# A GNN kernel: the out-direction pass streams the adjacency past the feature planes, out-degrees are counted from units in the ring, and the passes take groups of eight blocks

## What was changed

Pass 3 is written like the other passes: XB's planes are the weights and up to 500 columns of a_dram stream past them, the sums go through ScalarE, and a per-node factor RO (one over the out-degree, or over one where that is zero) multiplies the product afterwards. The out-degrees no longer come from a column of ones. In passes 0, 1 and 2 GpSimd (chunks 0, 2 and 4, one chunk in each pass) and ScalarE (chunk 1 in pass 0, chunk 3 in pass 1) read each matrix unit of their chunk out of the ring and add it up; VectorE makes RO of these sums before pass 3. A chunk's slots are loaded again only when the counting engine has read them as well. Groups have eight blocks (seven groups to a pass, the last of two blocks): two units of four blocks to each of the five chunks, so a group fills the ring's ten slots, and each weight load of XB is followed by a matmul for either unit. The layout of a_dram stays one of four blocks.

```diff
-QG = 4
+QG = 8
+UQ = 4
 CH = 5
 HC = NB // CH
 NGF = NB // QG
 NGA = NGF + 1
-UC = QG * HC * PITCH // 2
+NU = NB // UQ + 1
+UC = UQ * HC * PITCH // 2
...
-    a_dram = nc.dram_tensor("a_dram", (NGA, P, NB, QG * PITCH // 2), BF16).ap()
+    a_dram = nc.dram_tensor("a_dram", (NU, P, NB, UQ * PITCH // 2), BF16).ap()
...
+        READER = {(0, 0): red_pool, (1, 2): red_pool, (2, 4): red_pool, (0, 1): red_act, (1, 3): red_act}
+
+        def halves_of(n):
+
+            return [(u, min(UQ, n - UQ * u)) for u in range(-(-n // UQ))]
+
+        def sums_of(par, n):
+
+            if n <= UQ:
+                return PS[:, 2 * par:2 * par + 1, 0:n * BN]
+            return PS[:, 2 * par:2 * par + 2, 0:UQ * BN]
...
-            def sums_in(g, n, par):
-
-                S = group_sums(par)[0:BN, 0:n, :]
-                e.wait_ge(unit_used, CH * (NGA * 3 + g + 1))
-                settled(e)
-                step(e.tensor_scalar(AC[:, 0, 0:n], S[:, :, 2 * D], 1.0 / CSC, 1.0, ALU.mult, ALU.max))
-                step(e.tensor_scalar(AC[:, 0, 0:n], AC[:, 0, 0:n], XSC * CSC, None, ALU.mult))
-                step(e.reciprocal(AC[:, 1, 0:n], AC[:, 0, 0:n]))
-                inv = AC[:, 1, 0:n].unsqueeze(2).to_broadcast([BN, n, D])
-                step(e.tensor_tensor(AL[:, 0:n, :], S[:, :, D:2 * D], inv, ALU.mult), False)
-                step(e.tensor_tensor(MO[:, 0:n, :], S[:, :, 0:D], inv, ALU.mult))
-                mark(mor, e.tensor_tensor(MO[:, 0:n, :], MO[:, 0:n, :], AL[:, 0:n, :], ALU.add))
-
             def finish(p, g, n):
...
                 grp = group(g, n)
-                own = PS[0:BN, 5, QG * D:(QG + n) * D].rearrange("p (q d) -> p q d", d=D)
-                agg = PS[0:BN, 5, 0:n * D].rearrange("p (q d) -> p q d", d=D)
+                own = PS[0:BN, 5, 0:n * D].rearrange("p (q d) -> p q d", d=D)
+                agg = PS[0:BN, 6, 0:n * D].rearrange("p (q d) -> p q d", d=D)
                 z, u = Z[:, 0:n, :], U[:, 0:n, :]
-                inv = RC[:, grp].unsqueeze(2).to_broadcast([BN, n, D])
+                inv = (RO if p == 3 else RC)[:, grp].unsqueeze(2).to_broadcast([BN, n, D])
                 e.wait_ge(o_ready, NGA * p + g + 1)
                 if p == 2:
                     mark(ot, e.tensor_tensor(HS[:, grp, :], agg, inv, ALU.mult))
                     return
                 add = bias[0:BN, {0: 0, 1: 1, 3: 2, 4: 5}[p], :].unsqueeze(1).to_broadcast([BN, n, D])
                 if p == 3:
-                    mark(ot, e.tensor_tensor(z, own, add, ALU.add))
+                    step(e.tensor_tensor(z, own, add, ALU.add), False)
+                    mark(ot, e.tensor_tensor(u, agg, inv, ALU.mult))
                     step(e.tensor_tensor(z, z, HS[:, grp, :], ALU.add))
+                    step(e.tensor_tensor(z, z, u, ALU.add))
                 elif p == 4:
                     step(e.tensor_tensor(z, own, add, ALU.add))
                     mark(ot, e.tensor_tensor(z, agg, z, ALU.add))
...
+            def out_degrees():
+
+
+                e.wait_ge(red_pool, 3 * NGA)
+                e.wait_ge(red_act, 2 * NGA)
+                done = Steps(0)
+                e.tensor_reduce(RO[:, :], od_sum[:, :, :], AX, ALU.add).then_inc(od_step, 1)
+                e.wait_ge(od_step, done.mark())
+                for k, c in enumerate((1, 3)):
+                    e.tensor_reduce(RO[:, HC * c:HC * (c + 1)], od_act[:, 0:NU, HC * k:HC * (k + 1)].rearrange("p u h -> p h u"),
+                                    AX, ALU.add).then_inc(od_step, 1)
+                    e.wait_ge(od_step, done.mark())
+                e.tensor_scalar(RO[:, :], RO[:, :], 1.0 / CSC, 1.0, ALU.mult, ALU.max).then_inc(od_step, 1)
+                e.wait_ge(od_step, done.mark())
+                e.reciprocal(RO[:, :], RO[:, :]).then_inc(od_step, 1)
+                e.wait_ge(od_step, done.mark())
+
+            GROW = {0: (4, 0, 1, 1, 0), 1: (3 + QG + 3, 1, 1, 1, 0), 2: (0, 0, 1, 0, 0),
+                    3: (4 + QG + 3, 1, 1, 1, 0), 4: (2 + QG + 1, 1, 1, 0, 1)}
...
+            def out_counts(p, c, g, n, first):
+
+
+                for u, m in halves_of(n):
+                    s = 2 * c + u
+                    e.wait_ge(unit_in[s], 16 * ((NGA * p + g if u == 0 else NGF * p + g) + 1))
+                    settled(e)
+                    got = at_unit[0:BN, s, :, :, 0:BN]
+                    to = od_sum[:, HC * c:HC * (c + 1), :]
+                    if m == UQ:
+                        e.tensor_tensor(od_two[:, :, :, :], got[:, 0:2], got[:, 2:4], ALU.add).then_inc(pool_step, 1)
+                    else:
+                        e.tensor_copy(od_two[:, :, :, :], got[:, 0:2]).then_inc(pool_step, 1)
+                    e.wait_ge(pool_step, pool.mark())
+                    settled(e)
+                    e.tensor_tensor(od_one[:, :, :], od_two[:, 0, :, :], od_two[:, 1, :, :], ALU.add).then_inc(pool_step, 1)
+                    e.wait_ge(pool_step, pool.mark())
+                    settled(e)
+                    if first and u == 0:
+                        e.tensor_copy(to, od_one[:, :, :]).then_inc(pool_step, 1)
+                    else:
+                        e.tensor_tensor(to, to, od_one[:, :, :], ALU.add).then_inc(pool_step, 1)
+                    e.wait_ge(pool_step, pool.mark())
+                    settled(e)
+                e.sem_inc(red_pool, 1)
+
+            pool = Steps(0)
             with e.If(general > 0):
                 for c in range(1, 6):
                     general_sums(c)
+            with e.Else():
+                for b in range(2):
+                    e.wait_ge(at_stored[b], 16 * TURNS)
+                e.wait_ge(tr_ready, 2 * NTB * TURNS)
+                e.memset(od_sum[:, :, :], 0.0).then_inc(pool_step, 1)
+                e.wait_ge(pool_step, pool.mark())
+                for p, c in ((0, 0), (1, 2), (2, 4)):
+                    out_counts(p, c, 0, QG, True)
+                    with e.Fori(0, NGF - 1) as i:
+                        pool.enter(i, 6)
+                        out_counts(p, c, i + 1, QG, False)
+                        pool.leave(NGF - 1)
+                    out_counts(p, c, NGF, NB - NGF * QG, False)
 
             outv = out.rearrange("(b p) d -> p b d", p=BN)
             with e.Fori(0, NGF) as g:
...
+            def load_unit(p, g, n, c):
+
+                for u, m in halves_of(n):
+                    s = 2 * c + u
+                    if p == 3:
+                        to = ring[:, s, :].rearrange("p (j n) -> p j n", n=w)[:, :, 0:m * PITCH // 2]
+                        row = 2 * g + u if isinstance(g, int) else bass.ds(2 * g + u, 1)
+                        frm = a_dram[row, :, HC * c:HC * (c + 1), 0:m * PITCH // 2]
+                        if not isinstance(g, int):
+                            frm = frm.rearrange("a p j n -> (a p) j n")
+                    else:
+                        to = ring[:, s, 0:m * (UC // UQ)].rearrange("p (q n) -> p q n", q=m)
+                        frm = at_dram[c, :, bass.ds(QG * g + UQ * u, m), :]
+                    e.dma_start(to, frm).then_inc(unit_in[s], 16)
+
+            def load_group(p, g, n):
+
+
+                before = p - 1 if isinstance(g, int) and g == 0 else p
                 for c in range(CH):
-                    e.wait_ge(unit_used, CH * (NGA * p + g - 2) + c + 1)
-                    load_unit(p, g, n, c, par)
+                    e.wait_ge(unit_used, CH * (NGA * p + g - 1) + c + 1)
+                    settled(e)
+                    if (before, c) in READER:
+                        e.wait_ge(READER[before, c], NGA * p + g)
+                        settled(e)
+                    load_unit(p, g, n, c)
 
...
             def sums_out(p, g, n, par):
 
-                if p == 3:
-                    e.wait_ge(tr_mo, g + 1)
-                    e.activation(TM[:, 0:n // 2, :], PS[:, 4, 256:256 + n // 2 * BN].rearrange("p (q c) -> p q c", c=BN), ACT.Copy).then_inc(ts_mo, 1)
-                else:
-                    e.wait_ge(unit_used, CH * (NGA * p + g + 1))
-                    e.activation(AGT[:, par, 0:n * BN], PS[:, par, 0:n * BN], ACT.Copy).then_inc(agt_ready, 1)
+                e.wait_ge(unit_used, CH * (NGA * p + g + 1))
+                e.activation(AGT[:, 0:n * BN].rearrange("p (u c) -> p u c", c=min(n, UQ) * BN), sums_of(par, n), ACT.Copy).then_inc(agt_ready, 1)
                 if p in NORM0:
                     e.wait_ge(mv_ready, NORM0[p] + g + 1)
                     e.activation(lnsd[:, 0:n], lnmv[:, 0:n, 1], ACT.Sqrt, bias=epsc[0:BN, 0:1]).then_inc(sd_ready, 1)
+
+            def out_counts(p, c, g, n, act):
+
+
+                k = (1, 3).index(c)
+                for u, m in halves_of(n):
+                    s = 2 * c + u
+                    e.wait_ge(unit_in[s], 16 * ((NGA * p + g if u == 0 else NGF * p + g) + 1))
+                    settled(e)
+                    for h in range(HC):
```

(158 more changed lines are left out.)

90 lines of the change are left out of this document (28 added, 62 removed).

## The program it belongs to

```python
def mean_agg(feat, idx, n):            # layers 2 and 3
    return segment_sum(feat, idx, n) / max(segment_sum(1, idx, n), 1)[:, None]

x = layernorm(x + L0(x))               # edge weights: sigmoid(edge_attr @ ps_w.T)
h = relu(mean_agg(x[src], dst) @ W1_l.T + b1 + x @ W1_r.T)
x = layernorm(x + mean_agg(h[src], dst) @ W2_l.T + b2 + h @ W2_r.T)
agg_in, agg_out = mean_agg(x[src], dst), mean_agg(x[dst], src)
x = layernorm(x + x @ W_self + b_self + 0.5 * (agg_in @ W_s2d + b_s2d) + 0.5 * (agg_out @ W_d2s + b_d2s))
agg = segment_sum(x[src], dst)
x = layernorm(x + ((agg + (1 + eps) * x) @ W1 + b1) @ W2 + b2)
```

## Where the time went without the edit

| what | value |
|---|---|
| device time, median of 3 | 2421.02 us (2409.02 to 2427.04) |
| profiled execution: time, span | 2427.41 us, 2425.8 us |
| TensorE busy | 2056.0 us, 85% of the span |
| VectorE busy | 1587.7 us, 65% |
| ScalarE busy | 1035.3 us, 43% |
| GpSimd busy | 1060.5 us, 44% |
| chain that ended last | TensorE 63%, VectorE 19%, issue 8%, ScalarE 4% |
| GpSimd from 1,650 us to the last group | idle |

### Profiler output for the unedited kernel

One profiled execution on the slowest core, in us unless ns is written; L12 is line 12 of the kernel. 1 busy time (PEld: TensorE's weight loads), 2 busy tenths in 40 slices (PEclk: granted clock), 3 DMA queues, 4 the chain that ended last, 5 costly groups with the idle time before them and its releaser, 6 DMA issues.

```text
span 2425.8 us, 58263 instructions
## 1 busy us (share of the span) xinstructions
PE 2056.0 (85%) x19090; PEld 1734.6 (72%) x19090; DVE 1587.7 (65%) x4597; ACT 1035.3 (43%) x2106; POOL 1060.5 (44%) x946
## 2 busy tenths in 40 slices
PE   1049778999999777899998887989999999999898
PEld 1048767888888777888888787885555555899555
DVE  6688899888888899988888888731123310143323
ACT  0036676666666677666666575640111100010111
POOL 4646777666666777766666666500000000000011
PEclk9996888666666899766668686669999999999999
DMA  4423444333333334333334242329888798877785
GB/s 115 113 47 117 127 122 135 111 111 112 112 111 110 116 114 133 113 112 112 111 112 137 87 136 87 92 85 337 271 271 271 247 306 287 272 240 212 249 282 150
DMA packets 235424, 387.22 MB, mean 160 GB/s; under 512 B 63091, under 2 KB 172170, under 8 KB 228585
## 3 DMA queue, kind: packets, MB, share of 16 engines
q1 hardware_dynamic: 202918, 352.42, 44.9%
q0 software_dynamic: 32448, 34.04, 6.9%
HBM read 299.84 MB, written 86.43 MB: 159 GB/s over the span
## 4 chain that ended last, share of the span: by engine, by line
PE 63%; DVE 19%; issue 8%; ACT 4%; DMA 2%; POOL 2%; DVEq 1%; SPq 0%; ACTq 0%; POOLq 0%
PE PS L1602 22%; PE PS L1461 14%; PE PS L1452 6%; PE PS L1473 6%; PE PS L1439 6%; PE PS L1442 4%; DVE OHW L652 3%; PE PS L1599 3%; DVE KWH L636 3%; DVE KOH L626 2%; DVE LOH L626 2%; PE PS L1547 2%; ACT pairs L1281 1%; DVE ea L589 1%; POOL G L896 1%
## 5 line engine op out<-in xcount | busy, mean ns | idle before, releaser
L896 POOL DMA_INDIRECT G<-y_dram,srcc x850 | 949.9, 1118 | 446.8 <-issue 280.2
L1252 ACT ACTIVATE pairs<-PS 128x500 fp8e4<-128x500 f32 (+1 forms) x650 | 396.6, 619 | 490.0 <-PE PS L1442 247.6
L1602 PE MATMUL PS<-ring,XB 125*128 125x500 fp8e4 (+1 forms) x2600 | 558.6, 370 | 2.3 <-DMA ring<-at_dram 2.3
L1439 PE MATMUL PS<-KOH,LOH 128*128 128x100 f16 x3125 | 443.7, 246 | 119.5 <-DVE KWH L636 71.9
L1461 PE MATMUL PS<-Y,W 125*125 125x64 f32 x2500 | 475.6, 363 | 0.0
L1461 PEld LDWEIGHTS PS<-Y,W 125*125 125x125 f32 x2500 | 455.0, 279 | 0.0
L1602 PEld LDWEIGHTS PS<-ring,XB 125*128 125x128 f16 x2600 | 255.9, 99 | 257.2 <-issue 9.3
L1439 PEld LDWEIGHTS PS<-KOH,LOH 128*128 128x128 f16 x3125 | 325.5, 128 | 146.1 <-issue 83.8
L984 POOL DMA_DIRECT2D out<-OUTS x12 | 15.9, 1324 | 833.0 <-DVE OUTS L851 778.2
L1281 ACT ACTIVATE pairs<-PS 125x1024 fp8e4<-125x1024 f32 (+1 forms) x350 | 327.1, 935 | 38.9 <-PE PS L1452 38.0
L1452 PE MATMUL PS<-ident_b,pairs 128*128 128x128 bf16 x2500 | 259.6, 261 | 96.1 <-ACT pairs L1281 93.6
(11 more groups left out here) (215 smaller groups left out, 1608.4 us busy)
## 6 DMA issues: line engine op xcount, KB each, us to landing
ring<-at_dram SPq DMA_DIRECT2D x240, 640.0 KB, 4.7
ea<-edge_attr SPq DMA_DIRECT2D x52, 1088.0 KB
at_dram<-pairs SPq DMA_DIRECT2D x50, 800.0 KB
a_dram<-pairs SPq DMA_DIRECT2D x50, 768.0 KB
ring<-a_dram SPq DMA_DIRECT2D x60, 640.0 KB, 4.4
G<-y_dram,srcc POOLq DMA_INDIRECT x850
ring<-at_dram SPq DMA_DIRECT2D x20, 320.0 KB, 2.9
a_dram<-pairs SPq DMA_DIRECT2D x50, 32.0 KB
```

What stands on the lines that cost most here:

```text
L896: e.indirect_dma_start(out=to, out_offset=None, in_=table, in_offset=bass.IndirectOffsetOnAxis(ap=index, axis=axis)).then_inc(s, 16)
L1252: e.activation(to, frm, ACT.Copy, scale=CSC, saturate=False).then_inc(cnt_out, 1)
L1439: ins = e.matmul(PS[:, g % 2, at], LOH[:, t, :], KOH[:, t, :], start=True, stop=True)
L1602: ins = e.matmul(sums, XB[:, PLANE[p], h, 0:P], at_unit[0:BN, s, 0:n, k, 0:BN], start=h == 0, stop=h == NB - 1)
```

## Expected

TensorE was taken to set the time in the passes: 2421 - 18 - 9 + 4 = 2398 us without the counting, and 30 us for GpSimd's counting gave 2428 us, range 2388 to 2470 us.

## Measured

Change in run time: +4.4%.

The changed kernel took 2525.46 us (median of 4, 2518.32 to 2531.74), the kernel before beside it 2424.03 us: a ratio of 1.0439, 95% interval 1.0378 to 1.0501. The forecast of 2428 us, with a range up to 2470 us, missed it. In the ratios of the first three experiments two runs of the kernel before (2453.08 and 2454.14 us) are left out as executions in a slower state. The profiled execution has a span of 2516.7 us, 91 us over the one before.

A forecast was written before the change was run, and what follows sets the result against it.

The forecast's parts named there:

- 16 us of counting: Passes with ScalarE counting: 20 sums of 500 columns per group at 587 ns plus 208 ns each take 16 us.
- the fit: ScalarE's 16 us of sums just fit in a 24 us group before TensorE asks for the node's own terms.
- 9 to 23 us: GpSimd's 10,000 elements added per group take 9 to 23 us; at the upper bound the cycle is 27.5 us.
- 30 us: Over 18 full groups, GpSimd's late slot release costs up to 60 us; about half of that, 30 us, expected.
- 18 us less in pass 3: Pass 3, written like pass 0, should take some 152 us instead of about 170 us, so some 18 us go.
- 9 us less where it ends: End of pass 3: TensorE's two waits and its slower running behind each, put at 9 us and expected gone.
- 4 us more at the kernel's end: Last full group: VectorE has eight blocks to finish instead of four, adding about 4 us.
- the 2.7 and 2.5 us: End of pass 3: TensorE waits 2.7 us for the scaled sums and 2.5 us for ScalarE; expected gone.
- 2421 us: Whole kernel before the change: the starting time from which the forecast's savings and costs were counted.

The follow-up runs named there:

- the first three experiments: Changed kernel with pass 1's root after the count (2469.17 us), with ScalarE's second chunk counted in pass 2 (2469.38 us), or with nobody counting (2445.39 us).

## Looking back

### Why the prediction was wrong

**The main cause: ScalarE's order of work in pass 1.** The prediction gave ScalarE 16 us of counting in a group of 24 us and found that it just fits before TensorE asks for the node's own terms. The size was generous: the 20 sums took some 12.5 us. The step that failed is the fit, because it left out what stands ahead of the sums. In pass 1, the first counted pass with a layer norm at its end, ScalarE waits in program order for VectorE's statistics of the group just finished, 11.88 us in one group, with the count, and the copy that TensorE needs, queued behind that wait. From handing over the sums to the finished copy it took 25.9 us there, where TensorE came to the product of the own rows after 18.1 us, so TensorE stood for 5.6 to 8.0 us in five of the six full groups and 6.7 us in the short one, and its products behind each stand ran slower, at a granted clock of 0.50. Pass 1 went from 152 to 210 us. Moving the root behind the count, with every instruction kept, brought pass 1 back to 161 us and the kernel from 2525.46 to 2469.17 us, measured in another comparison; counting the same chunk in pass 2 instead brought 2469.38 us, and there ScalarE still waited 11.84 us in pass 1, but with no count behind it TensorE waited for nothing in the full groups after the first. Pass 0 of the changed kernel has the same count without the root ahead of it and takes 163 us. The wait itself is older, 5.34 us for a group of four blocks in the kernel before, with nothing urgent behind it. It is 9.76 us for a group of eight without any count, and in the group with 11.88 us the last 2 us come with GpSimd's additions, which slow VectorE. They are not the main cause: in a group where ScalarE waited 9.75 us TensorE still stood for 6.08 us.

**GpSimd: near in size, not in place.** The prediction took 9 to 23 us for its additions in a group and 30 us as their likely cost over the kernel, spread over the groups. They took about 20.2 us (two halves of 4.65, 2.27 and 2.55 us, and the gaps between them), and with the reload 24.7 us for a group against TensorE's 24.25 us. So the loop is close to balance, and the loss lies at the ends of the passes: TensorE waited 4.84 us for a slot at the start of pass 1, 5.80 us at the end of pass 2 and 2.72 us early in pass 0, and none of these waits is there without counting. With ScalarE's order mended, all of the counting, ScalarE's part with it, costs 22 us in passes 0 to 2 (477 us against 455 us without any count). That this is near the 30 us is in part luck, as it arises elsewhere. The prediction also quoted the Trainium skill, GPSIMD Engine Reference, section Performance versus the Vector engine, with 4497 ns for an add of 2048 fp32 elements, about 2.2 ns each. Here an add of fp8 to f16 took 4676 ns for 2500 elements, and the two of f16 took 2280 and 2461 ns for 1250, so 1.8 to 2.0 ns each; the types differ, and for this kernel the measurement decides.

**The streamed pass: right in kind, smaller in size.** Forecast was 18 us less in pass 3, and 9 us less where it ends with 4 us more at the kernel's end. Without any count pass 3 went from 170 to 156 us, 14 us in place of 18 us. Pass 4, into which the waits at pass 3's end fall, went to 165 us from 169 us in the first trace of the kernel before, but from 166 us in two more, so 1 to 4 us in place of 5 us. The 9 us were too much for two reasons. Three of them were a slower clock behind two waits in one trace; the kernel before, taken again, has the same waits and no slow products behind them (20 products of 500 columns take 4.41 us at a granted clock of 1.00, against 5.71 us in the first trace, where it was 0.50 for the first 2.6 us):

```profile
2252.71 0.33 PE L1556 MATMUL PS<-ident_f,MO 125*128 125x125 f32 x1 [2.70 <-DVE MO L810]
2252.88 4.41 PE L1602 MATMUL PS<-ring,XB 125*128 125x500 fp8e4 x20
```

And one wait stayed at pass 3's end, for ScalarE's copy, 2.95 us in the changed kernel, from TensorE's timeline:

```profile
2349.35 0.76 PE L1666 MATMUL PS<-WX,TS 128*125 128x128 f32 x2 [2.95 <-ACT TS L1432]
2349.90 4.29 PE L1692 MATMUL PS<-ring,XB 125*128 125x250 fp8e4 x19
2355.43 2.51 PE L1692 MATMUL PS<-ring,XB 125*128 125x500 fp8e4 x11 [1.25 <-issue]
```

The prediction expected such waits to be gone; this one stands where the 2.7 and 2.5 us of the kernel before stood. The last group has two blocks, so its products end before the copy is there. The 1.25 us behind it, 2.8 and 3.3 us in two other kernels with the change, are a stand for which the profile shows no cause. Passes 0 to 2 without any count are 6 us longer than before (455 against 449 us), which the prediction had not put in; the groups of eight are what is left there of the change.

**The first stage: taken as fixed, 29 us longer, cause open.** The sum started from 2421 us and so assumed that the passes begin where they did. They began at 1666 us in place of 1637 us, and at 1661 to 1669 us in the traces of all five kernels with the change. The instructions of the 25 turns are the same. What differs is TensorE's granted clock, 0.67 to 0.68 against 0.72 from 200 to 1,600 us. It did not stand longer there: its waits for VectorE's tile KWH come to 28 us in the changed kernel against 69 us before, and those for ScalarE to 111 us against 108 us. The kernel before, with no instruction changed and some tiles allocated wider, also started its passes at 1662 us at a clock of 0.67, and took 1.0014 times (0.9965 to 1.0063) the time of the unaltered one on the same chip. So the late start is not the change's alone. Putting VectorE's dropped instructions back did not bring the early start to the changed kernel (1661 us). Whether the change makes the late start more likely is not shown, but the times speak for it: where three of the kernels with the change ran beside the kernel before on one chip, five of eight runs of the kernel before took 2409 to 2415 us and the others 2439 to 2454 us, while none of the twelve runs with the change was more than 14 us shorter than the traced run of its kernel, which had a late start. Why it would do so is open.

Laid side by side, the traces share out the 91 us of span: 29 us in the first stage, 49 us from ScalarE's order, 22 us from the counting in passes 0 to 2, 6 us from the groups of eight, minus 16 us in passes 3 and 4, which is 90 us in whole numbers. These are differences from one trace to the next, so they must add up; what they show is the size of each share.

### What to carry to other kernels

An engine with free time is not free at every point of its program: before giving ScalarE a new piece of work, list what it waits for ahead of that piece and what others need behind it, pass by pass, since a wait that was harmless becomes a delay for all that is queued after it. When work must be added, put it into the stage where nothing urgent follows (the same count was free in pass 2), or ahead of a long wait, so that it fills the wait. And a stage that a change does not touch can still move by more than the gain one looks for, so compare stage by stage and not only the totals.

### What the runs showed of the hardware that was not expected

VectorE's instructions grew long while GpSimd was adding. Groups of instructions from 1,660 to 2,040 us, first without counts, then in the changed kernel (mean ns of one is the number before the second bar):

```profile
L849 DVE TENSOR_TENSOR Z<-Z,U 125x512 f32<-125x512 f32 x12 | 8.3, 691 | 0.4
L851 DVE TENSOR_SCALAR HS<-Z 125x512 f32 x6 | 2.6, 428 | 0.9 <-DVE Z L849 0.2
L852 DVE TENSOR_SCALAR XB<-Z 125x512 f32 x6 | 2.5, 422 | 0.0
```

```profile
L851 DVE TENSOR_SCALAR HS<-Z 125x512 f32 x6 | 21.3, 3546 | 0.9 <-DVE Z L849 0.2
L849 DVE TENSOR_TENSOR Z<-Z,U 125x512 f32<-125x512 f32 x12 | 17.0, 1417 | 0.4
L852 DVE TENSOR_SCALAR XB<-Z 125x512 f32 x6 | 13.3, 2221 | 0.0
```

An instruction with one input of 512 columns went from 428 to 3546 ns on the mean; one GpSimd addition takes 2.3 to 4.7 us. It is GpSimd and not ScalarE's reading: in pass 1 of the kernel with ScalarE's second chunk counted in pass 2, where GpSimd alone counts, the addition of the residual took 2532 ns on the mean, against 692 ns without counts. VectorE had room for it in these passes, though it lengthens the chain to the statistics that ScalarE waited for, from 9.76 us without counts to 11.84 us in that pass. The Trainium skill, SBUF — State Buffer, section Who interferes with whom, says that GpSimd and certain VectorE instructions hold a shared pair of ports in turn, the later one waiting for the whole instruction of the other; the trace agrees, with 428 against 3546 ns.

The second thing is the first stage's granted clock, 0.67 or 0.72 for the same instructions, with which the start of the passes lay between 1629 and 1662 us in the kernel before; whether the clock sets the pace there or follows it is not shown.
